# A state-space mixer kernel: the work of a chunk slot reordered, and four small jobs moved between engines

### What is the reference?

```python
hs, B, C = silu(conv(x @ W_hs + ...)); gate = x @ W_gate
xch    = hs * dt                                  # dt product
L      = exp(segsum(dt * A))                      # 128x128 for each head
Y      = (C B^T * L) @ xch + C @ state * exp(A_cum)
state  = decay * state + B^T @ (xch * decay_states)
y      = (Y + hs * D) * silu(gate)                # skip product hs * D
out    = y * rsqrt(mean(y * y) + EPS) * norm_w    # squares
x     += out @ W_out                              # norm_w is folded into W_out
```

### Which lines change?

TensorE prepares the next chunk (B and C, the first half of the hidden values, the first two quarters of differences) before the diagonal part of Y instead of after it; the state comes after both gate tiles in every slot; the sum of squares runs before the last convolution tile instead of after the output product. The dt product is written by ScalarE straight from PSUM, in 16 activations of 64 columns with a scale from memory, in place of two copies on ScalarE and one multiply on VectorE. The skip product (8 activations of 128 columns a slot) and the scaling of the output weights (8 activations of 512 columns, in the slots with z = 0, spread between the convolution copies) go from GpSimd to ScalarE. The squares have a buffer of their own; VectorE folds eight blocks to two with two adds, and TensorE sums the two. VectorE's and ScalarE's streams are put in a matching order, and the loads of the decay rows are issued later in the slot. The core of the diff:

```diff
+        def pe_squares(pe, g, z, last):
+
+            n = 8 * g + z
+            dv_sq.wait(pe, 2 * n + 2)
+            if not last:
+                ac_xc.wait(pe, 2 * n + 3)
+            for j in range(2):
+                mm = nc.tensor.matmul(BT[1][:, 0:1], sq[:, j, :], ones1[:, :], start=(j == 0), stop=(j == 1))
+            mm.then_inc(pe_ss.sem, 1)
+
         def pe_slot(pe, g, z, tiles, bank, last):
             n = 8 * g + z
             h, c = z // CH, z % CH
             tok = slice(c * P, (c + 1) * P)
-            ttok = slice(z * P, (z + 1) * P)
+            nxt = (g, z + 1) if z < NT - 1 else (g + 1, 0)
+            step, mine = tiles
 
             if z > 0:
                 for u in range(2):
@@ -542,8 +551,12 @@
                         mm = nc.tensor.matmul(BY[u][:, i * P:(i + 1) * P], st[:, (4 * u + i) * P:(4 * u + i + 1) * P],
                                               act2[:, h, JC, tok], start=(i == 0), stop=True, skip_group_check=True)
                     mm.then_inc(pe_yo.sem, 1)
-
-            dv_xc.wait(pe, n + 1)
+            if not last:
+                pe_pre(pe, *nxt)
+                pe_hidden(pe, *nxt, 0)
+                pe_diff(pe, *nxt, (0, 1))
+
+            ac_xc.wait(pe, 2 * n + 2)
             for u in range(2):
                 if z > 0:
                     dv_yo.wait(pe, skip_first(g, z, 2) + u + 1)
@@ -559,36 +572,22 @@
                                               start=(z == 0), stop=True, skip_group_check=True)
                 mm.then_inc(pe_yd.sem, 1)
 
-            nxt = (g, z + 1) if z < NT - 1 else (g + 1, 0)
-            step, mine = tiles
-            if mine and not last:
-                pe_pre(pe, *nxt)
-                pe_hidden(pe, *nxt, 0)
-            def state():
-
-                if z == NT - 1:
-                    return
+            if not last and mine:
+                pe_hidden(pe, *nxt, 1)
+            if step:
+                for u in range(2):
+                    release_a(pe, g, z, u)
+                    pe_tile(pe, step, "gate", 2 * (z % CH) + u, bank())
+            if z < NT - 1:
                 po_xd.wait(pe, skip_last(g, z, 1) + 1)
                 for u in range(2):
                     dv_yd.wait(pe, 2 * n + u + 1)
                     nc.tensor.matmul(BY[u][:, :], BC[:, z % 2, P:], xd[:, u * 512:(u + 1) * 512],
                                      start=True, stop=True).then_inc(pe_st.sem, 1)
-
-            for u in range(2):
-                if step:
-                    release_a(pe, g, z, u)
-                    pe_tile(pe, step, "gate", 2 * (z % CH) + u, bank())
-                if mine and u == 0 and not last:
+            if not last:
+                pe_diff(pe, *nxt, (2, 3))
+                if not mine:
                     pe_hidden(pe, *nxt, 1)
-                if not mine and u == 0:
-                    state()
-                    if not last:
-                        pe_pre(pe, *nxt)
-                        pe_hidden(pe, *nxt, 0)
-            if mine:
-                state()
-            elif not last:
-                pe_hidden(pe, *nxt, 1)
 
             def tile(r):
 
@@ -600,19 +599,14 @@
                     ac_raw.wait(pe, RAW * ((2 * step[0] + step[1]) * PT + mine[r] - 1))
                 pe_tile(pe, step, "conv", mine[r], bank())
 
-
-            if not last:
-                pe_diff(pe, *nxt, (0, 1))
-            tile(0)
-            tile(1)
-            if not last:
-                pe_diff(pe, *nxt, (2, 3))
-            tile(2)
-            tile(3)
+            for r in range(len(mine)):
+                if r == len(mine) - 1:
+                    pe_squares(pe, g, z, last)
+                tile(r)
             pe.wait_ge(wo_set, 17 * g + 17)
-            if tiles[1]:
-
-                ac_raw.wait(pe, RAW * ((2 * tiles[0][0] + tiles[0][1]) * PT + tiles[1][-1]))
+            if mine:
+
+                ac_raw.wait(pe, RAW * ((2 * step[0] + step[1]) * PT + mine[-1]))
             elif step:
                 dv_sg.wait(pe, gates_done(n, 0))
             else:
@@ -623,10 +617,8 @@
             for j in range(JT):
                 mm = nc.tensor.matmul(BA[b][:, :], yt[:, j * P:(j + 1) * P], wo[:, j, :], start=(j == 0), stop=(j == JT - 1))
             mm.then_inc(pe_out.sem, 1)
-            dv_sq.wait(pe, n + 1)
-            if not last:
-                ac_xs.wait(pe, 2 * n + 3)
-            nc.tensor.matmul(BT[1][:, 0:1], sqs[:, :], ones1[:, :], start=True, stop=True).then_inc(pe_ss.sem, 1)
+            if not mine:
+                pe_squares(pe, g, z, last)
 
...
-        def ac_xs_copy(act, g, z, u):
+        def ac_xdt(act, g, z, u):
             n = 8 * g + z
-            dv_xc.wait(act, n)
-            dv_sq.wait(act, n - 1)
+            h, c = z // CH, z % CH
             pe_hs.wait(act, 2 * n + u + 1)
-            nc.scalar.copy(xs[:, u * 512:(u + 1) * 512], BT[1 - u][:, :]).then_inc(ac_xs.sem, 1)
-
-        def ac_exps(act, g, z, quarters):
+            if u == 0:
+                act.wait_ge(d_pk[h], 48 * g + 48)
+                pe_yd.wait(act, 2 * n)
+                po_xd.wait(act, skip_last(g, z, 1))
+            for i in range(HG // 2):
+                hh = u * (HG // 2) + i
+                o = nc.scalar.activation(xch[:, hh * HP:(hh + 1) * HP], BT[1 - u][:, i * HP:(i + 1) * HP], ACT.Copy,
+                                         scale=pk[:, h, c, O_DT + hh:O_DT + hh + 1])
+            o.then_inc(ac_xc.sem, 1)
+
+        def ac_skip(act, g, z):
+
+            n = 8 * g + z
+            h, c = z // CH, z % CH
+            act.wait_ge(d_pk[h], 48 * g + 48)
+            dv_act.wait(act, (2 * g + h) * PT + PT)
+            dv_yd.wait(act, 2 * n)
+            for j in range(JT):
+                o = nc.scalar.activation(hd[:, j * P:(j + 1) * P], act2[:, h, j, c * P:(c + 1) * P], ACT.Copy,
+                                         scale=Ds[:, h, j:j + 1])
+            o.then_inc(ac_hd.sem, 1)
+
+        def ac_weigh(act, g, i):
+
+            act.wait_ge(wo_set, 17 * g + 16)
+            act.wait_ge(d_pk[0], 48 * g + 48)
+            for j in (2 * i, 2 * i + 1):
+                o = nc.scalar.activation(wo[:, j, :], wo[:, j, :], ACT.Copy, scale=nw[:, 0, j:j + 1])
+            if i == JT // 2 - 1:
+                o.then_inc(wo_set, 1)
+
+        def ac_relu(act, g, z, q):
             n = 8 * g + z
             pe_yd.wait(act, 2 * n)
-            for q in quarters:
-                pe_df.wait(act, 4 * n + q + 1)
-                nc.scalar.activation(em[:, q, :], BD[q % 2][:, :], ACT.Relu, scale=-1.0).then_inc(ac_mn.sem, 1)
-            for q in quarters:
-                ac_mn.wait(act, 4 * n + q + 1)
-                nc.scalar.activation(em[:, q, :], em[:, q, :], ACT.Exp, scale=-1.0).then_inc(ac_ex.sem, 1)
+            pe_df.wait(act, 4 * n + q + 1)
+            nc.scalar.activation(em[:, q, :], BD[q % 2][:, :], ACT.Relu, scale=-1.0).then_inc(ac_mn.sem, 1)
+
+        def ac_exp(act, g, z, q):
+            n = 8 * g + z
+            ac_mn.wait(act, 4 * n + q + 1)
+            nc.scalar.activation(em[:, q, :], em[:, q, :], ACT.Exp, scale=-1.0).then_inc(ac_ex.sem, 1)
 
         def ac_slot(act, g, z, tiles, bank, last):
             n = 8 * g + z
-            h = z // CH
             nxt = (g, z + 1) if z < NT - 1 else (g + 1, 0)
             step, mine = tiles
-            for u in range(2):
-                if mine and not last:
-                    ac_xs_copy(act, *nxt, u)
-                if u == 0:
-                    for p, i in left_over(g, z):
-                        ac_tile_tanh(act, p, i)
-                if step:
-                    ac_gate_tanh(act, step, 2 * (z % CH) + u, bank())
-                if not mine and not last:
-                    ac_xs_copy(act, *nxt, u)
+            left = left_over(g, z)
 
             def copy(r):
                 if r < len(mine):
@@ -732,24 +743,50 @@
                 if r < len(mine) - 1:
                     ac_tile_tanh(act, step, mine[r])
 
+            def weigh(i):
+                if z == 0:
+                    ac_weigh(act, g, i)
+
             if not last:
-                ac_exps(act, *nxt, (0, 1))
+                ac_xdt(act, *nxt, 0)
+                if mine:
+                    ac_xdt(act, *nxt, 1)
+            if step:
+                ac_gate_tanh(act, step, 2 * (z % CH), bank())
+            for p, i in left:
+                ac_tile_tanh(act, p, i)
+            if not last:
+                ac_relu(act, *nxt, 0)
+                ac_relu(act, *nxt, 1)
+            if step:
+                ac_gate_tanh(act, step, 2 * (z % CH) + 1, bank())
+            if not last:
+                ac_exp(act, *nxt, 0)
+                ac_exp(act, *nxt, 1)
+            dv_gg.wait(act, n + 1)
+            pe_ss.wait(act, n)
+            nc.scalar.activation(sq[:, :, :], yt[:, :].rearrange("p (j t) -> p j t", j=JT), ACT.Square).then_inc(ac_sq.sem, 1)
+            if not last:
+                ac_relu(act, *nxt, 2)
```

(202 more changed lines are left out.)

2 lines of the change are left out of this document (removed).

### Where does the old version spend its time?

One profiled execution on the slowest core, in us unless ns is written; L12 is line 12 of the kernel. 1 busy time (PEld: TensorE's weight loads), 2 busy tenths in 40 slices (PEclk: granted clock), 3 DMA queues, 4 the chain that ended last, 5 costly groups with the idle time before them and its releaser, 6 DMA issues. The chain is left out here.

```text
span 2934.0 us, 40765 instructions
## 1 busy us (share of the span) xinstructions
PE 2590.2 (88%) x14016; PEld 1766.8 (60%) x14016; DVE 2150.2 (73%) x3375; ACT 1275.0 (43%) x2537; POOL 621.1 (21%) x520
## 2 busy tenths in 40 slices
PE   3579989989999898998999899899698889999899
PEld 2456666666666666666666667665485444444388
DVE  5478888888788878878878888887554646777364
ACT  2344545454453544544445444543222236666421
POOL 2122222212213222221321312223211011110031
PEclk7789999999999999999999999999798889999999
DMA  2322222223222222221322222211102401111000
GB/s 105 78 56 62 61 75 66 54 55 86 56 68 71 64 57 78 66 53 53 87 59 63 75 59 63 79 45 30 76 0 83 165 28 39 39 39 33 1 11 18
DMA packets 194992, 172.58 MB, mean 59 GB/s; under 512 B 31264, under 2 KB 157296, under 8 KB 193136
## 3 DMA queue, kind: packets, MB, share of 16 engines
q1 hardware_dynamic: 189344, 168.13, 20.5%
q10 hardware_dynamic: 5456, 2.00, 0.3%
HBM read 151.70 MB, written 18.38 MB: 58 GB/s over the span
## 5 line engine op out<-in xcount | busy, mean ns | idle before, releaser
L490 PE MATMUL bank<-xh,wh 128*128 128x512 f32 x1152 | 478.9, 416 | 110.7 <-DVE G L824 61.4
L624 PE MATMUL bank<-wo,yt 128*128 128x512 f32 x1024 | 468.1, 611 | 3.8 <-DVE yt L879 2.1
L490 PE MATMUL bank<-xh,wl 128*128 128x512 f32 x1152 | 458.7, 398 | 0.0
L490 PE MATMUL bank<-xl,wh 128*128 128x512 f32 x1152 | 456.5, 396 | 0.0
L790 DVE SCALAR_TENSOR_TENSOR cacc<-raw,cwh,cacc 128x512 f32<-128x512 f32 x480 | 398.7, 831 | 11.3
L624 PEld LDWEIGHTS bank<-wo,yt 128*128 128x128 f32 x1024 | 200.2, 198 | 232.4 <-issue 229.0
L490 PEld LDWEIGHTS bank<-xh,wh 128*128 128x128 f32 x1152 | 220.1, 191 | 165.2 <-DVE G L824 70.1
L698 ACT COPY xs<-bank 128x512 f32<-128x512 f32 x128 | 75.1, 587 | 449.9 <-PE bank L516 449.9
L674 ACT ACTIVATE cth<-cacc 128x512 f32<-128x512 f32 x160 | 102.2, 639 | 346.7 <-DVE cacc L790 346.5
L490 PEld LDWEIGHTS bank<-xh,wl 128*128 128x128 f32 x1152 | 220.3, 191 | 50.3
L490 PEld LDWEIGHTS bank<-xl,wh 128*128 128x128 f32 x1152 | 221.1, 192 | 40.3
(11 more groups left out here) (248 smaller groups left out, 4951.4 us busy)
## 6 DMA issues: line engine op xcount, KB each, us to landing
xn<-w_hs_dram SPq DMA_DIRECT2D x112, 256.0 KB, 2.7
EC<-ecum_scratch SPq DMA_DIRECT2D x112, 256.0 KB, 8.3
xn<-w_gate_dram SPq DMA_DIRECT2D x80, 256.0 KB, 3.0
wo<-w_out_dram SPq DMA_DIRECT2D x8, 2048.0 KB, 8.2
rawx<-w_gate_dram SPq DMA_DIRECT2D x48, 256.0 KB, 3.0
rawx<-w_hs_dram SPq DMA_DIRECT2D x48, 256.0 KB, 2.7
qk_scratch<-at_part SPq DMA_DIRECT2D x48, 256.0 KB
at_qT<-qk_scratch SPq DMA_DIRECT2D x32, 192.0 KB, 2.6
```

Of the source, the lines that this page charges most:

```text
L490: mm = nc.tensor.matmul(BA[bank][:, :], w[:, s, k, :], x[:, k, tok], start=(k == 0 and m == 0), stop=(k == KC - 1 and m == 2))
L624: mm = nc.tensor.matmul(BA[b][:, :], yt[:, j * P:(j + 1) * P], wo[:, j, :], start=(j == 0), stop=(j == JT - 1))
```

### How fast was the old version?

| What | Before |
|---|---|
| Median of three runs | 2931.42 us (2930.26 to 2935.69) |
| Profiled execution, its own time | 2935.76 us |
| Profiled execution, span | 2934.0 us |
| TensorE busy | 2590.2 us (88%) |
| VectorE busy | 2150.2 us (73%) |
| ScalarE busy | 1275.0 us (43%) |
| GpSimd busy | 621.1 us (21%) |
| TensorE busy from 500 to 1500 us (mixer alone) | 919.7 of 1000 us |
| VectorE busy there | 828.4 us |
| ScalarE busy there | 470.6 us |
| Mean granted clock there | 0.98 |

### What did the forecast say?

The prediction took TensorE to bound the mixer, with idle time almost all waits for VectorE. It summed 2931 - 137 + 30 + 48 + 15 = 2887 us and forecast 2885 us, range 2815 to 2935.

### Faster or slower?

The kernel now needs 4.8% less time.

| | Before | Changed |
|---|---|---|
| Median | 2933.56 us (2930.26 to 2935.73, 4 runs) | 2792.44 us (2790.36 to 2793.30, 4 runs) |
| Profiled execution, span | 2934.0 us | 2791.5 us |
| TensorE busy, 500 to 1500 us | 919.7 us | 977.3 us |
| VectorE busy there | 828.4 us | 746.7 us |
| ScalarE busy there | 470.6 us | 694.5 us |

The ratio is 0.9519 with a 95% interval of 0.9502 to 0.9535: 141 us faster.

What follows compares the result with a forecast made beforehand.

Steps and rivals of the forecast that it cites:

- the waits that go: TensorE's waits for VectorE's gate tile, sum of squares and masked B and C: 2.1 us a slot, 137 us saved over 64 slots.
- ScalarE releasing banks late: In slots with four convolution tiles ScalarE, about 30 of 32 us filled, copies late: 0.5 us a slot, 30 us lost.
- the weight scaling: In eight z = 0 slots the output product waits for scaling behind the last convolution copy: about 6 us each, 48 us.
- The reason given for them: Gate tile late as VectorE stood before the dt product, idle 62.9 us for ScalarE's copies; reduce of 1,886 ns delayed squares.
- the 2.1 us that the prediction took off VectorE: VectorE's work per slot was to fall about 2.1 us, with the dt product gone and two adds replacing the reduce.
- ScalarE's price a slot: Sixteen dt and eight skip activations on ScalarE were to cost 5 to 8 us a slot, less two copies of 587 ns.
- The 15 us for extra products and waits that remain: On TensorE, one more pair of one-column products, plus remaining waits, were to add 15 us to the total.

### Why was the prediction right or wrong?

Direction right, size wrong: forecast 2885 us (2815 to 2935), measured 2792.44, a gain three times the forecast 46 us. Three terms of the sum failed by their size: the waits that go, put at 137 us, gave 173; ScalarE releasing banks late, put at 30 us, did not show in the changed kernel; the weight scaling, put at 48 us, cost 32.

**Main cause, as the runs showed it.** Two things, measured apart. The new order of the streams alone, with all the work where it was, took 2846.87 us: 90 of the 141 us. Nearly all of that is in the slots without convolution tiles, which fell from 24.9 and 23.8 us to 20.0 and 18.5 with the order alone, exactly as in the changed kernel. Putting the next chunk's preparation back to its old place in just those slots, and the last four, cost half of the whole gain (2866.25 us), though the wait that came was for ScalarE's moved work and not the one from before. The other 51 us came when VectorE's load fell as well, from 87% of a window with the order alone to 75%: with the order alone TensorE waited 31.3 us of 1000 for the sum of squares, with the moves too not at all. No one of the moved jobs brought this by itself. The moves without the order gained 23 us.

**The waits that go, 137 us: undersized.** The prediction added up three waits of TensorE and scaled them to 64 slots. All three went, but with the weight scaling back on GpSimd, which takes away the change's one new wait, the gain was 173 us. Of that, the time from the first to the last output product fell by 169 us (1849.5 to 1680.4). Three parts of it show in the traces. First, all idle time of TensorE in that stretch fell from 147 to 25 us, with waits that the prediction left out, such as the one for ScalarE between the differences (14.6 us). Second, the granted clock: at 0.50 TensorE worked for 68 us before and for 14 us in that kernel, so half the speed cost 34 and 7 us by estimate, and no list of waits holds that. Third, some 20 us that are neither; idle time understates a wait also where the clock stays at 1.00: in one slot the output product held TensorE for 7.97 us up to the sum of squares in place of 6.87, and the list says 0.94. As a mean of groups 1 to 6 a slot of the changed kernel shortened from 30.37 to 27.95 us. The Trainium skill ("Trainium Kernel Development and Optimization", Performance Expectations) calls matmul busy time a bad metric for how close a kernel is to its roofline, because matmuls are pipelined. The trace agrees: TensorE's busy time for each slot fell too, from 27.95 to 27.24 us, with no less to compute. The clock makes up only about a third of that, by the same estimate with 37 us of work at 0.50 in the changed kernel.

**The reason given for them: right for what it named, but not the whole.** The prediction said that the gate tile was late because VectorE stood before the dt product, and that the squares ended late because of the reduce. With the four jobs moved and every stream in its old order, the wait for the gate tile (33.0 us in the window before) was gone, and those for the squares and for B and C fell from 21.6 and 15.9 us to 4.3 and 5.2. That kernel still took 2913.70 us, as two waits for ScalarE came in their place, 18.9 us for the differences and 30.0 us for the weights. The new order alone also brought the gate tile's wait to 4.2 us and that for B and C to 2.8, but left 31.3 us for the squares. In the new order neither job counts by itself: with the dt product alone back on VectorE the kernel took 2785.49 us, and with the reduce alone back 2781.42, neither slower than the change. What the prediction lacked is a price for the order: it priced the preparation by the row for B and C alone, 15.9 us in the window or 31 us over 64 slots; the slots without convolution tiles gave 73 us.

**Left out: VectorE beside GpSimd.** The same VectorE instructions, the convolution and the low part of the weights, took 836 and 974 to 1,239 ns before, 751 and 684 after the skip product and the scaling had left GpSimd, and 862, 854 and 765 with the skip product alone put back there. That is about 2.3 us a slot ((836 - 751) ns x 7.5 + (974 - 684) x 3 + (1,239 - 685) x 1.5, counts from 33 slots), more than the 2.1 us that the prediction took off VectorE. It also made most of the wait for B and C in the slots without convolution tiles: in 14 of them VectorE's subtraction for the low part of the weights, ahead of B and C, took 2.06 or 2.07 us beside the skip product, in place of 0.68, and TensorE waited 1.7 to 2.3 us. The strongest case is the same subtraction at 7.21 us beside GpSimd's 7.02 us. The Trainium skill ("SBUF — State Buffer", section "SBUF: two separate sides") says that VectorE and GpSimd share one pair of ports, that a VectorE instruction with two SBUF inputs and a GpSimd instruction that reads SBUF take it in turn for their whole length, and that the later one fully blocks. The trace agrees, and shows the other side of the rule as well, in VectorE's timeline of the changed kernel while GpSimd multiplied from 1127.07 to 1128.98 us:

```profile
1127.11 1.28 DVE L934 TENSOR_TENSOR st<-st,bank 128x512 f32<-128x512 f32 x2
1128.31 1.22 DVE L880 TENSOR_TENSOR em<-em,BC 128x512 f32<-128x512 f32 x1
```

The state's adds, with one input in PSUM, took 1.28 us for two, as they do elsewhere; the next multiply, with two in SBUF, took 1.22 in place of 0.68 and ended after GpSimd.

**ScalarE's price a slot, 5 to 8 us less two copies: right, at the low end.** 16 dt activations took 3.38 us and 8 skip activations 2.46; less 1.17 that is 4.7 us. By busy time, 14.3 us a slot became 19.3.

**ScalarE releasing banks late, 30 us: not there.** In the changed kernel no convolution tile waits in the window, and the slots with three convolution tiles in the middle of a group are all 28.70 us, with no idle time of TensorE listed. Only the slots behind the weight scaling are late, and that is part of the next term. With the scaling back on GpSimd TensorE waited 8.9 us of 1000 for ScalarE's copies, but with the new order alone, where ScalarE has its old load, it waited 10.0 us for the same, so the new load did not make it. The 15 us for extra products and waits that remain were about right: with the two adds replaced by one reduce, and so one pair of one-column products less, those slots took 28.51 us, 12 us over 64 slots.

**The weight scaling, 48 us: right mechanism, too large.** The output product waits 5.66 us in each slot with z = 0, 45.3 us in all, as forecast, and then takes 9.26 us up to what follows in place of 6.91, as the granted clock is at 0.50 for part of it: 19 us over eight slots that the forecast did not have. But putting the scaling back on GpSimd gained only 32 us, because there it held VectorE for 7 us; the price is the difference of two ways, not the wait alone.

### What carries over to other kernels?

When an engine stands idle in short waits, measure a wait from start to start against a slot that lacks it, and look for the slots with the least other work, as they have nothing to hide a chain behind; preparing the next round ahead of the present one's own wait was worth more there than any single job moved off a busy engine. Read the granted clock behind the longer waits as well, for part of their price is paid after they end. Moves between engines may pay only together: before keeping each, undo it alone, as here the weight scaling and the two adds cost time. A job given to GpSimd was paid by VectorE where VectorE had two inputs in SBUF, so put it where VectorE works from PSUM, or idles.

### What did the runs show of the hardware?

- A VectorE instruction with two inputs in SBUF stood still for the whole of a GpSimd multiply: 7.21 us for 0.68 us of work beside a GpSimd instruction of 7.02 us.
- TensorE's granted clock was at 0.50 in 19 stretches of the mixer before, 71.7 us together, each begun during a wait of 1.7 to 3.1 us or within 2.0 us of its end; in one of them a matmul of the output product took 1.17 us in place of 0.60. Behind the waits of 5.66 us for the weights the output product took 9.26 us on average, in place of 6.91.
- Small ScalarE activations overlap: 16 of 128x64 with a scale from memory in 3.38 us, 0.21 us for each, while each is listed with 357 ns; 8 of 128x128 in 2.46 us, listed with 412 ns. Counting listed durations would have put the dt and skip products at 9.0 us a slot in place of 5.8.
- One reduce over eight strided blocks took 1,886 ns before and the two adds together 1.1 us (39.5 us for 36 slots), and still the reduce was the faster kernel by 14 us once VectorE had slack, since the adds leave TensorE a pair of products more.
